# First keys of a four-layer cross-attention kernel: four pieces on landing, plain 32-bit first values, and a longer warm-up

### What is the reference?

```python
def layer(x, ctx, Wq, Wk, Wv, Wo, bo):          # layers 0, 1, 3
    q, k, v = x @ Wq, ctx @ Wk, ctx @ Wv         # split into 16 heads of 64
    logits = q @ k.T * 64 ** -0.5 + col_bias     # col_bias: suppressed token columns, from the masks
    return softmax(logits) @ v @ Wo + bo + x
```

### What does the change do?

The first context and the first keys weights are packed into one input, `ctxT_wk`, and land in one tile in four pieces, one for each 128-row part of the contraction. `first_keys` does both key halves of a piece when it has landed. The small loads of masks and tokens move to ScalarE's queue. The first values are plain 32-bit matmuls on unsplit operands, so the split of the first values weights is gone, and GpSimd in place of VectorE makes the low part of the context. The warm-up has 13 matmuls before the first queries and none behind them. The first scores come after one piece of values, and the second, third and fourth query groups come after the first, second and third scores. VectorE does all seven bias steps of layer 0 ahead of everything else. The unit-1 keys weights load ahead of the rest of the queries weights.

```diff
-WARM_UP, WARM_UP_AGAIN = 5, 1
+WARM_UP = 13
...
-    {"queries": "4100", "scores": "30000000", "transpose": "12122210", "attend": "00000001", "output": "01100011", "turn": "1"},
+    {"queries": "3111", "scores": "20000000", "transpose": "12122210", "attend": "00000001", "output": "01100011", "turn": "1"},
...
-QUERY_SLOTS = ((-1, -1, 1), (-1, 0, 0), (-1,), (-1, 0, 0))
+QUERY_SLOTS = ((0, 1, 2), (-1, 0, 0), (-1,), (-1, 0, 0))
...
-            sp.dma_start(masks[:], io["masks"]).then_inc(sems["dma_masks"], 16)
-            sp.dma_start(tok_i[:], io["tokens"]).then_inc(sems["dma_masks"], 16)
-            for i in range(2):
-                part = slice(i * CTC // 2, (i + 1) * CTC // 2)
-                sp.dma_start(ctx_raw[:, part], io["ctxT"][:, part]).then_inc(sems[f"dma_ctx{i}"], 16)
-                sp.dma_start(wk_raw[:, 0, part], io["wk"][0][:, part]).then_inc(sems[f"dma_ctx{i}"], 16)
+            for c in range(CTC):
+                sp.dma_start(first[:, c], io["ctxT_wk"][c]).then_inc(sems[f"dma_ctx{c}"], 16)
             sp.dma_start(wv_raw[0][:], io["wv"][0]).then_inc(sems["dma_wv0"], 16)
+            sp.dma_start(wk_raw[:, 1], io["wk"][1]).then_inc(sems["dma_wk1"], 16)
             sp.dma_start(wq[:, 0, :, first_quarter:], io["wq"][0][:, :, first_quarter:]).then_inc(sems["dma_wq0"], 16)
-            unit_weights(1)
+            sp.dma_start(wv_raw[1][:, :, 0:QW], io["wv"][1]).then_inc(sems["dma_wv1"], 16)
...
+            def first_keys():
+
+                for c in range(CTC):
+                    pe.wait_ge(sems[f"dma_ctx{c}"], 16)
+                    for p in range(2):
+                        last = nc.tensor.matmul(piece_bank(NUMBER[("keys", 0, p)])[:, 0:TP], wk_first[:, c, p * P:(p + 1) * P],
+                                                ctx_raw[:, c, :], start=(c == 0), stop=(c == CTC - 1))
+                        if c == CTC - 1:
+                            last.then_inc(sems["pe_p"], 1)
...
+                if p == 0:
+                    pe.wait_ge(sems["pool_wk"], u)
+                    if u == 1:
+                        pe.wait_ge(sems["pool_ctx"], CTC)
...
+            def values(dst, u, t):
                 if u == 0:
+                    if t == 0:
+                        pe.wait_ge(sems["dma_wv0"], 16)
                     for c in range(CTC):
+                        last = nc.tensor.matmul(dst[0:TK, 0:QW], ctx_raw[:, c, t * TK:(t + 1) * TK], wv_raw[0][:, c, :],
                                                 start=(c == 0), stop=(c == CTC - 1))
                     return last
...
+            nc.scalar.dma_start(masks[:], io["masks"]).then_inc(sems["dma_masks"], 16)
+            nc.scalar.dma_start(tok_i[:], io["tokens"]).then_inc(sems["dma_masks"], 16)
...
-            for k in range(EARLY_STEPS):
+            for k in range(BIAS_STEPS):
                 token_bias(0, k)
...
-            values_weights(0)
+            for c in range(CTC):
+                pool.wait_ge(sems["act_ctx"], c + 1)
+                low(ctxT[LO][:, c, :], ctx_raw[:, c, :], ctxT[HI][:, c, :]).then_inc(sems["pool_ctx"], 1)
             keys_weights(1)
             values_weights(1)
```

More of the change, by code:

```diff
@@ L36 @@
 BIAS_STEPS = 7
-EARLY_STEPS = 3
 KV_HEADS, HD2 = 4, 16
@@ L190, in split @@
             return [sb(name + "_hi", shape, F32R), sb(name + "_lo", shape, F32R)]
-        ctx_raw = sb("ctx_raw", [P, CTC, TP])
+        first = sb("first", [P, CTC, TP + QW])
+        ctx_raw, wk_first = first[:, :, 0:TP], first[:, :, TP:]
         ctxT = split("ctxT", [P, CTC, TP])
@@ L246, in program @@
         ps_s, ps_t, ps_p, ps_pv, ps_o = bank[0:2], bank[2:4], bank[4:6], bank[6], bank[7]
-        names = """dma_masks dma_rows dma_ctx0 dma_ctx1 dma_x_wq dma_wk0 dma_wk1 dma_wv0 dma_wv1 dma_wq0 dma_wq1 dma_wo0 dma_wo1
+        names = """dma_masks dma_rows dma_ctx0 dma_ctx1 dma_ctx2 dma_ctx3 dma_x_wq dma_wk0 dma_wk1 dma_wv0 dma_wv1 dma_wq0 dma_wq1 dma_wo0 dma_wo1
             dma_wk2 dma_wq2 dma_wo2 dma_out
@@ L251, in program @@
             act_ctx act_wk act_wv act_wk2 act_p act_exp act_t act_o act_root
-            dve_ctx dve_p dve_wv dve_max dve_inv dve_norm dve_t dve_o dve_acc dve_step dve_table dve_ms dve_xn
-            pool_const pool_wk pool_wv pool_wk2 pool_norm pool_base"""
+            dve_p dve_max dve_inv dve_norm dve_t dve_o dve_acc dve_step dve_table dve_ms dve_xn
+            pool_const pool_ctx pool_wk pool_wv pool_wk2 pool_norm pool_base"""
         sems = {n: ctx.enter_context(nc.semaphore(n)) for n in names.split()}
@@ L291, in unit_weights @@
             def unit_weights(u):
-                if u == 2:
-                    sp.wait_ge(sems["pe_p"], NUMBER[("keys", 0, 1)] + 1)
-                elif u > 2:
+                if u > 2:
                     sp.wait_ge(sems["pool_wk"], u - 2)
                 sp.dma_start(wk_raw[:, u % 2], io["wk"][u]).then_inc(sems[f"dma_wk{u % 2}"], 16)
-                if u >= 2:
-                    sp.wait_ge(sems["pool_wv"], u - 1)
                 if u == 2:
-                    sp.wait_ge(sems["dve_wv"], 1)
+                    sp.wait_ge(sems["pe_p"], NUMBER[("values", 0, TCH - 1)] + 1)
+                elif u > 2:
+                    sp.wait_ge(sems["pool_wv"], u - 2)
                 if u == V2_UNIT:
@@ L354, in three @@
                 return last
-            def keys(dst, u, p):
[L357 to L365, removed]
+            def first_keys():
[6 more added lines that the diff above has]
+                            last.then_inc(sems["pe_p"], 1)
+            def keys(dst, u, p):
                 if p == 0:
                     pe.wait_ge(sems["pool_wk"], u)
+                    if u == 1:
+                        pe.wait_ge(sems["pool_ctx"], CTC)
                 return three(dst[:, 0:TP], lambda a, c: wk[a][:, u % 2, c, p * P:(p + 1) * P],
@@ L372, in values @@
             def values(dst, u, t):
+                if u == 0:
+                    if t == 0:
+                        pe.wait_ge(sems["dma_wv0"], 16)
+                    for c in range(CTC):
+                        last = nc.tensor.matmul(dst[0:TK, 0:QW], ctx_raw[:, c, t * TK:(t + 1) * TK], wv_raw[0][:, c, :],
+                                                start=(c == 0), stop=(c == CTC - 1))
+                    return last
                 if t == 0:
[L374 to L377, removed]
+                    pe.wait_ge(sems["pool_wv"], u)
                 width = values_width(u)
@@ L530, in _ @@
                     output(step[1])
-                else:
+                elif step == ("keys", 0, 0):
+                    first_keys()
+                elif step != ("keys", 0, 1):
                     piece(NUMBER[step])
-                    if step == ("queries", 0, 0):
-                        warm_up(WARM_UP_AGAIN)
         @block.scalar
@@ L602, in split_context @@
                 for c in range(CTC):
-                    if c % (CTC // 2) == 0:
-                        act.wait_ge(sems[f"dma_ctx{c // (CTC // 2)}"], 32)
+                    act.wait_ge(sems[f"dma_ctx{c}"], 16)
                     copy(ctxT[HI][:, c, :], ctx_raw[:, c, :]).then_inc(sems["act_ctx"], 1)
+            nc.scalar.dma_start(masks[:], io["masks"]).then_inc(sems["dma_masks"], 16)
+            nc.scalar.dma_start(tok_i[:], io["tokens"]).then_inc(sems["dma_masks"], 16)
             scored = None
@@ L627, in _ @@
                         split_context()
-                        split_values_weights(0)
                     elif step == ("values", 0, 0):
                         split_keys_weights(1)
-                    elif step == ("values", 0, 2):
+                    elif step == ("queries", 0, 1):
                         split_values_weights(1)
@@ L767, in _ @@
             step_done(nc.vector.tensor_scalar(hi_sign[:], is_low[:], -2.0, 1.0, ALU.mult, ALU.add))
[L769 to L778, removed]
             def tokens_and_masks():
@@ L812, in _ @@
                     piece(NUMBER[step])
[L813 to L818, removed]
                 if scored is not None:
@@ L847, in values_weights @@
             def values_weights(u):
-                pool.wait_ge(sems["act_wv"], u + 1)
-                chunks = slice(0, CTC // 2 if u == 0 else CTC)
+                pool.wait_ge(sems["act_wv"], u)
                 width = slice(0, values_width(u))
-                low(wv[LO][u % 2][:, chunks, width], wv_raw[u % 2][:, chunks, width], wv[HI][u % 2][:, chunks, width]).then_inc(sems["pool_wv"], 1)
+                low(wv[LO][u % 2][:, :, width], wv_raw[u % 2][:, :, width], wv[HI][u % 2][:, :, width]).then_inc(sems["pool_wv"], 1)
             def scale_probs(n):
@@ L934 @@
     for b in range(CORES):
-        ctxT = np.zeros((P, CTC, TP), f32)
-        ctxT[:, :, 0:T] = chunk_rows(a["ctx_2048"][b].T)
+        ctxT_wk = np.zeros((CTC, P, TP + QW), f32)
+        ctxT_wk[:, :, 0:T] = chunk_rows(a["ctx_2048"][b].T).transpose(1, 0, 2)
+        ctxT_wk[:, :, TP:] = wk[0].transpose(1, 0, 2)
```

(2 more changed lines are left out.)

### What did one profiled run look like?

The page is one execution under the profiler, slowest core; times in us unless marked ns, Lnnn a source line. Parts: engine busy times, 40 slices in busy tenths (PEclk is TensorE's granted clock), DMA queues, the critical chain, the costliest instruction groups (busy, mean ns, idle before and its releaser), DMA issues.

```text
span 234.5 us, 4368 instructions; the slowest of 8 cores (230.3 to 234.5 us)
## 1 busy us (share of the span) xinstructions
PE 220.5 (94%) x1542; PEld 196.0 (84%) x1542; DVE 162.5 (69%) x460; ACT 128.2 (55%) x336; POOL 72.6 (31%) x50
## 2 busy tenths in 40 slices
PE   6499999969999999999989999999999799999994
PEld 5359899859988999999878799879988699988892
DVE  1446578976578843766987974578899438868972
ACT  2244378545566442668546664558778425554750
POOL 1033425712544340127935513013862500000000
PEclk9999899979999999999999999999999999999999
DMA  5999799942022586002640403000000000000000
GB/s 107 265 305 306 253 251 325 328 152 89 13 79 89 103 230 207 4 0 49 185 128 14 138 30 91 1 1 3 0 0 4 0 0 4 0 0 3 0 3 20
DMA packets 8292, 22.17 MB, mean 95 GB/s; under 512 B 880, under 2 KB 3808, under 8 KB 7888
## 3 DMA queue, kind: packets, MB, share of 16 engines
q1 hardware_dynamic: 8272, 21.90, 31.7%
HBM read 21.78 MB, written 0.11 MB: 93 GB/s over the span
## 4 chain that ended last, share of the span: by engine, by line
PE 80%; DVE 9%; DMA 3%; issue 3%; ACT 2%; SPq 1%; POOL 1%; DVEq 0%; ACTq 0%
PE bank L353 48%; PE bank L475 9%; PE bank L460 7%; PE bank L517 5%; PE bank L399 4%; PE bank L363 3%; DMA wk_raw<-in_wk 3%; DVE pT_lo L660 2%; PE bank L492 2%; DVE chosen L674 1%; PE bank L453 1%; DVE probs L719 1%; DVE chosen L672 1%; PE bank L424 1%; ACT pT_hi L539 1%
## 5 line engine op out<-in xcount | busy, mean ns | idle before, releaser
L353 PE MATMUL bank<-wv_hi,ctxT_hi 128*125 128x256 f32 (+1 forms) x144 | 44.1, 307 | 1.2 <-DVE v_lo L660 0.8
L353 PE MATMUL bank<-wv_lo,ctxT_hi 128*125 128x256 f32 (+1 forms) x144 | 41.2, 286 | 0.0
L353 PE MATMUL bank<-wv_hi,ctxT_lo 128*125 128x256 f32 (+1 forms) x144 | 41.1, 286 | 0.0
L836 POOL TENSOR_TENSOR wv_lo<-wv_raw,wv_hi 128x1024 fp32r<-128x1024 f32 (+2 forms) x12 | 28.7, 2394 | 36.2 <-ACT wv_hi L539 36.2
L582 ACT ACTIVATE probs<-probs,neg_max 112x375 f32<-112x375 f32 x64 | 38.2, 605 | 3.1 <-DVE neg_max L719 3.1
L836 POOL TENSOR_TENSOR wk_lo<-wk_raw,wk_hi 128x1024 fp32r<-128x1024 f32 (+1 forms) x12 | 27.8, 2318 | 30.1 <-ACT wk_hi L539 30.1
L539 ACT ACTIVATE pT_hi<-bank 125x336 fp32r<-125x336 f32 x64 | 25.3, 446 | 16.2 <-PE bank L475 16.2
L353 PE MATMUL bank<-ctxT_hi,wk_hi 128*128 128x376 f32 x92 | 32.7, 356 | 0.0
L660 DVE TENSOR_TENSOR pT_lo<-bank,pT_hi 125x336 fp32r<-125x336 f32 x64 | 29.5, 501 | 3.5 <-ACT pT_hi L539 3.2
L353 PE MATMUL bank<-ctxT_lo,wk_hi 128*128 128x376 f32 x92 | 30.9, 335 | 0.0
L353 PE MATMUL bank<-ctxT_hi,wk_lo 128*128 128x376 f32 x92 | 30.7, 334 | 0.0
(11 more groups left out here) (95 smaller groups left out, 451.1 us busy)
## 6 DMA issues: line engine op xcount, KB each, us to landing
wv_raw<-in_wv SPq DMA_DIRECT2D x11, 512.0 KB, 4.8
wk_raw<-in_wk SPq DMA_DIRECT2D x11, 512.0 KB, 5.9
wo<-in_wo SPq DMA_DIRECT2D x3, 1024.0 KB, 13.6
x_wq<-in_wq SPq DMA_DIRECT2D x2, 1024.0 KB, 9.4
wk_raw<-in_wk SPq DMA_DIRECT2D x3, 256.0 KB, 7.7
x_wq<-in_wq SPq DMA_DIRECT2D x1, 768.0 KB, 10.0
ctx_raw<-in_ctxT SPq DMA_DIRECT2D x2, 376.0 KB, 6.0
wv_raw<-in_wv_wide SPq DMA_DIRECT2D x1, 640.0 KB, 4.3
```

The source lines that it names most:

```text
L353: last = nc.tensor.matmul(dst, lhs(a, c), rhs(b, c), start=(i == 0), stop=(i == total - 1))
L836: return nc.gpsimd.tensor_tensor(dst, raw, hi.bitcast(F32), ALU.subtract)
```

### How long did it take before?

| | |
|---|---|
| time, median of 3 | 236.46 us |
| the profiled execution's own time; its span on the slowest core | 236.59 us; 234.5 us |
| TensorE matmuls, busy | 220.5 us (94%) |
| VectorE, ScalarE, GpSimd, busy | 162.5, 128.2, 72.6 us |
| share of the chain that ended last | TensorE 80%, VectorE 9%, DMA 3% |
| read from memory | 21.78 MB |

### What was expected?

Bound by transfers and TensorE's clock before the first scores, then by nearly always busy TensorE. Work done at 26.54 us would end at 21.3, 5.2 us gained and carried to the end: 231.3 us, range 229.3 to 234.0.

### Did it help?

Slower: a run takes 6.3% more time than it did.

The kernel after took 251.22 us (median of four launches, 250.88 to 251.89), the kernel before 236.43 beside it: ratio 1.0628, 95% interval 1.0589 to 1.0667. One fact about the launches is needed to read this: in each of the four, at least two pairs of neighbouring cores were granted a mean TensorE clock of 0.87 to 0.88 (others 0.98 to 1.00), and the slowest core sets the time.

A forecast was written before the change was run, and what follows sets the result against it.

The forecast's parts named there:

- A gain at the start should reach the end: After the first scores: TensorE nearly always busy and order as before, so the 5.2 us gained at the start should last.
- the sum: Start of kernel: keys to 13.6 us, scores 15.3 to 16.0, remaining values and two query groups to 21.3; 5.2 us gained.
- the estimates: First context and keys weights: quarters replace halves, pieces at 8.0, 9.2, 10.4 and 11.5 us.
- not near 7: Warm-up of 26 instructions: TensorE's clock expected to rise near 7 us, warm-up to end at 7.5.
- not 5.5: Kernel before, start: the clock was taken to rise after some 5.5 us of unbroken work.
- the work done before at 26.54: Work through first scores, rest of values and two query groups: forecast to end at 21.3 us, 5.2 us gained.
- Waiting between pieces keeps the clock low: Rival, first keys: they end at 18.5 us, only 1.5 us gained, 235.0 us; chance of within 2% 0.41.

### Why was the prediction wrong?

**The outcome.** Forecast: 231.3 us, faster by 2.2%; measured 251.2, slower by 6.3%. The main cause is the granted TensorE clock: in all four launches at least two pairs of neighbouring cores had a mean of 0.87 to 0.88 of it, in the profiled one because it stood at 0.81 from about 12 to 176 us. In one launch the cores at a mean of 0.87 needed 247.2 to 248.7 us, and the others, with the same program at 0.98 to 1.00, 228.5 to 232.9. Layer 1 took 67.5 us at 0.81 against 60.3 at 1.00; layer 3, at 1.00 again, took 45.4 against 45.5. The added 16 us are not the cost of an instruction of the change: launches of the same kernel without a low pair (two neighbouring cores whose mean clock is under 0.93) took 234.27 to 235.38 us. Even these lie above the forecast range of 229.3 to 234.0, by the second miss below.

**The step that failed.** "A gain at the start should reach the end" supposes that what follows runs at the same clock as before. Every price in the sum was of TensorE at half or at full speed; a clock between the two was in none. The trace of before had it: all four cores of one die were granted 0.81 from about 21 to 26 or 27.5 us, here core 6 (us; busy us of PE, with its instructions; granted clock; DMA share; GB/s):

```profile
22.00:24.00 2.00, 2.00 (x16) 0.81 0.97 211
24.00:26.00 2.00, 1.79 (x13) 0.82 1.02 310
26.00:28.00 2.00, 2.00 (x15) 1.00 0.99 401
```

One of its three launches took 248.46 us; its clocks are not on record. A launch near 249 us was to be had for either kernel; no rival named it, and all that is slower by over 2% was given a chance of 0.02.

**What the warm-up has to do with it.** With the old warm-up the changed kernel had no low pair in 21 launches, 11 of them on a chip on which the kernel before had one in 11 of 22; in these launches the new order did not by itself bring the fall. With the long warm-up it had them in 8 of 14: in all four of the first result, whose chip is not on record, in three of four on one chip, in one of six on another. Only this last chip had both warm-ups, and one of six against none of eleven does not tell them apart. The values in three rounded passes instead of plain 32-bit ones still gave three of five, so the plain values are not needed. A longer warm-up alone, in the kernel before, gave none of ten, but there the clock was at half for part of the first keys on seven of the eight cores; with full-speed keys it gave one of seven.

**Open.** Whether the change makes such launches more frequent is not settled. The kernel before took over 248 us in 15 of its 61 launches, but in one of 25 on one chip and in 11 of 22 on another, and on the latter the changed kernel had fewer (one of six). Those 22 came in blocks, four launches without a low pair, four with, five without, five with, then four mixed, so they say less than 22 independent ones would. What decides for a pair and a launch was not found. That no launch with the old warm-up fell holds for the 21 that were made, and is not shown to be the warm-up's doing; why the kernel before, with the same warm-up, falls nevertheless was not tried.

**The start, nearly right.** In a launch without low pairs the keys ran from 8.35 to 13.67 us (forecast 8.5 to 13.6). The pieces landed within 0.4 us of the estimates, but that the start agrees so well is partly luck: the 26 warm-up instructions took 4.64 us and ended at 6.16, not 7.5, as the clock rose at 4.6 us (from then on a warm-up instruction started every 0.11 us, until then every 0.21) and not near 7 (in the kernel before it rose some 6 us after the keys began, not 5.5); the queries ended at 7.91, and the keys then waited 0.44 us for a first piece that came at 8.35, not 8.0. The first values waited for their weights until 14.57 (forecast 13.2), so the first scores ended at 17.26 instead of 16.0. The second keys began at 21.84; with the third query group, about 0.9 us, still to do, the work done before at 26.54 was done at 22.7: 3.8 us gained, not 5.2.

**The gain that did not reach the end.** Of these, 2.2 us were left at the end of layer 0 (83.3 instead of 85.5) and at the end (229.4 instead of 231.7). The new order leaves TensorE less to do behind two weight splits of ScalarE and a normalisation of 2.58 us on VectorE, and at 36 to 38.8 us it stood still for 2.80 us, after which the clock went to half and the fourth queries took 2.05 us. The kernel before has a stall of its own, 1.8 us at 47 to 49 us, with the clock at half behind it, so the net cost is about 1.6 us. On one chip, without low pairs, the changed kernel was at 0.9939 of before, with the old warm-up at 0.9997, and the kernel before with full-speed first keys and nothing else changed was, on another chip, at 0.9946. This points to the clock of the first keys as the source of the gain: without it the pieces, plain values and order gave nothing measurable.

**The rival.** "Waiting between pieces keeps the clock low" did not happen: the keys ended at 13.67 us, not 18.5. Its 235.0 us is close to the launches without a low pair, but they came there by the later stall. The way in which the time rose was not on the list. That the clock of one pair of cores can set the time of all eight should have been.

### What carries over to other kernels?

Where all eight cores load TensorE, read the granted clock of every core, launch by launch, before a time is laid to a change: a program can have two times 6% apart, and four launches can all fall on one side. Look in the trace of before for a stretch between half and full clock; if there is one, give it a chance and a price (here some 12% on a layer for as long as it lasts). A gain at the start counts only after the next stall: find which wait comes next when the work ahead of it is shortened.

### What did the runs show of the hardware?

The low clock is granted to pairs of neighbouring cores (0 and 1, 2 and 3, 4 and 5, 6 and 7): in every launch whose clocks were recorded, both cores of a pair fell or neither. In the profiled launch of 251.89 us cores 0 and 1 fell between 12.0 and 12.6 us, cores 2 and 3 between 14.5 and 15, the others between 12 and 13.1, and all came back between 174 and 176.5. In the kernel before, cores 4 and 5 came back at about 27.4 us, cores 6 and 7 at about 26. The Trainium skill (TensorE: Matmul & The Clock Gate, section "Seeing it yourself") tells of a peak-current limiter that takes a whole die to 13/16 of the clock and holds it while the load lasts. 13/16 is 0.8125, and the trace's 0.81 agrees. The unit does not, as pairs of one die differ in one launch, and the full clock came back while TensorE was busy without a break (4.00 of the 4 us from 174 to 178). That the low clock is this limiter's doing no run here shows.

It came back after a stall: TensorE was busy for 1.77 of the 4 us from 38 to 42, the clock then went to half (mean 0.55 from 42 to 46 us), and it came back to 0.81, not to 1.00. In the kernel before, in a launch of 236.59 us, the full clock was given back after 5 to 6 us.

A clock of 0.81 did not cost 1/0.81 here. In layer 1 a split 376-column key matmul started every 0.19 us instead of every 0.17, and the layer took 12% longer, not 23%.

How often a pair falls differed between chips for one kernel: the kernel before, one launch of 25 on one chip and 11 of 22 on another.

In the first microseconds the clock row reads 1.00 although the first ten key instructions of before start every 0.64 us and the last six every 0.32. It seems to show a change only from the first one that is recorded on; early speed is read from the matmuls.
